# Edge scores of one attention layer scattered to two tables in turn, and weight products placed two slots later

**Profiler page.** The page is one execution under the profiler, slowest core; times in us unless marked ns, Lnnn a source line. Parts: engine busy times, 40 slices in busy tenths (PEclk is TensorE's granted clock), DMA queues, the critical chain, the costliest instruction groups (busy, mean ns, idle before and its releaser), DMA issues. The chain is left out here.

```text
span 4202.1 us, 44730 instructions
## 1 busy us (share of the span) xinstructions
PE 3077.1 (73%) x13806; PEld 1909.2 (45%) x13923; DVE 1780.7 (42%) x3617; ACT 1276.9 (30%) x2024; POOL 1227.6 (29%) x1150
## 2 busy tenths in 40 slices
PE   5655465467687778753788578888959998879995
PEld 3322232154354444433455244864545555546663
DVE  4577777674355555536464331741220002221111
ACT  0233333251376667621143111730213301000000
POOL 0477777500466667620042001410100000000001
PEclk9876767688799899885889788999979998889998
DMA  7567666542567767634411110011025301044622
GB/s 301 173 191 206 190 194 194 162 163 87 172 203 206 214 199 201 206 108 139 158 39 39 37 68 19 29 49 42 28 78 186 120 5 64 1 173 186 231 108 75
DMA packets 155384, 550.85 MB, mean 131 GB/s; under 512 B 44306, under 2 KB 46738, under 8 KB 149492
## 3 DMA queue, kind: packets, MB, share of 16 engines
q0 software_dynamic: 66864, 275.66, 22.5%
q1 hardware_dynamic: 88388, 273.44, 18.4%
HBM read 558.38 MB, written 61.41 MB: 147 GB/s over the span
## 5 line engine op out<-in xcount | busy, mean ns | idle before, releaser
L797 PE MATMUL psum<-from_hot,to_hot 128*128 128x512 bf16 x2283 | 804.8, 443 | 366.0 <-DVE from_hot L732 357.3
L797 PEld LDWEIGHTS psum<-from_hot,to_hot 128*128 128x128 bf16 x2400 | 265.0, 110 | 874.1 <-issue 511.3
L799 PE MATMUL psum<-from_hot,to_hot 128*128 128x128 bf16 x2400 | 584.1, 243 | 97.1 <-DVE from_hot L732 86.6
L784 ACT ACTIVATE to_hot<-distance,ones 128x640 bf16<-128x640 f16 x480 | 397.5, 828 | 644.7 <-PE psum L799 637.6
L562 PE MATMUL psum<-weights,HT 128*128 128x384 f32 (+7 forms) x1800 | 569.2, 478 | 29.8 <-DVEq L586 14.5
L726 DVE TENSOR_TENSOR summed<-source_rows,target_rows 128x776 f32<-128x776 f32 (+1 forms) x320 | 308.5, 964 | 455.7 <-DMA target_rows<-to_rows,to_row 454.9
L693 POOL DMA_INDIRECT source_rows<-from_rows,from_row x320 | 325.9, 1019 | 492.1 <-POOLq L523 395.2
L562 PEld LDWEIGHTS psum<-weights,HT 128*128 128x128 f32 x1800 | 339.6, 203 | 257.8 <-issue 69.6
L781 ACT ACTIVATE distance<-iota,minus_to 128x640 f16<-128x640 f16 x480 | 390.0, 812 | 184.0 <-PEq L523 183.9
L701 POOL DMA_INDIRECT grid<-score,cell x320 | 341.8, 1068 | 250.0 <-DMA grid<-score,cell 134.3
L892 POOL TENSOR_SCALAR sum_t<-broad,scores 128x640 f32<-128x640 f32 x95 | 181.3, 1915 | 734.6 <-POOLq L1430 633.5
(11 more groups left out here) (355 smaller groups left out, 3842.4 us busy)
## 6 DMA issues: line engine op xcount, KB each, us to landing
gate<-in_L_ffn_w_gate SPq DMA_DIRECT2D x18, 2304.0 KB, 8.4
up<-in_L_ffn_w_up SPq DMA_DIRECT2D x18, 2304.0 KB, 14.6
down<-in_L_ffn_w_down SPq DMA_DIRECT2D x18, 2304.0 KB, 19.7
wl<-in_L_ffn_Wl SPq DMA_DIRECT2D x16, 1536.0 KB, 7.5
weights<-in_L_gnn_W SPq DMA_DIRECT2D x8, 2304.0 KB
log_t<-log_counts SPq DMA_DIRECT2D x50, 320.0 KB, 3.2
weights_turned<-in_L_gnn_W_turned SPq DMA_DIRECT2D x36, 384.0 KB, 4.4
grid<-zeros SPq DMA_DIRECT2D x4, 3200.0 KB, 24.0
```

The lines of the kernel that those rows point to most:

```text
L784: nc.scalar.activation(to_hot[:, j % HOTS], distance[:, j % 2], ACT.Relu, bias=m.ones[:, 0:1], scale=-1.0).then_inc(to_ready.sem, 1)
L797: nc.tensor.matmul(wide(t), rows, from_hot[:, slot, 0:512], start=first, stop=last)
L799: ins = nc.tensor.matmul(narrow(t), rows, from_hot[:, slot, 512:NP], start=first and t % 4 == 0, stop=last and t % 4 == 3 or last and t == ...
```

**Timings so far.**

| | us |
|---|---|
| median of 3 runs (4208.56 to 4219.72) | 4218.82 |
| the profiled execution's own time | 4203.81 |
| its span | 4202.1 |
| edge stage of the 8-head layer, first gather to last scatter | 143 to about 812 |
| end of the table filling, about | 106 |
| edge stage of the 1-head layer | 1081 to 1830 |
| one VectorE addition of two 128 x 776 f32 tiles (L726), mean | 0.964 |
| TensorE busy | 3077.1 (73%) |
| VectorE busy | 1780.7 (42%) |
| GpSimd busy | 1227.6 (29%) |

**Reference program.**

```python
def gatv2(x, src, dst, Ws, bs, Wd, bd, attn):
    H, D = attn.shape
    fs = (x @ Ws + bs).reshape(-1, H, D)
    fd = (x @ Wd + bd).reshape(-1, H, D)
    e = jax.nn.leaky_relu(fs[src] + fd[dst], 0.2)
    logits = jnp.einsum('ehd,hd->eh', e, attn)
    m = jax.ops.segment_max(logits, dst, num_segments=N)
    ex = jnp.exp(logits - m[dst])
    denom = jax.ops.segment_sum(ex, dst, num_segments=N)
    alpha = ex / denom[dst]
    out = jax.ops.segment_sum(alpha[:, :, None] * fs[src], dst, num_segments=N)
    return jax.nn.elu(out)
```

**Change tried.** The one-head layer's table becomes two tables, filled with -1e30 in place of zeros from a second filler tile of 160 columns; the zero filler shrinks from 800 to 640 columns. Scatters go to the tables in turn, and one waits for the scatter two before it. The attention block loads both tables and takes their elementwise maximum on VectorE, once for each of the five row tiles. The 8-head layer keeps one table. The list of weight pieces that TensorE places between its count products gets four empty places at its head; the list is dealt out evenly over up to 19 places in each pass.

```diff
-    m.zeros = one("zeros", [P, 800], F32)
+    m.zeros = one("zeros", [P, 640], F32)
+    m.floor = one("floor", [P, 160], F32)
...
         self.pieces = [piece for n, (v, _) in enumerate(self.items) for piece in [(n, k) for k in range(v.kk)] + [None] * 3]
+        self.pieces = [None] * 4 + self.pieces
...
-        for table in (m.grid, m.grid1, m.tokens):
+        sp.wait_ge(m.c["floor_ready"].sem, m.c["floor_ready"].at(1))
+        for table, filled in ((m.grid, m.zeros), (m.grid1[0], m.floor), (m.grid1[1], m.floor), (m.tokens, m.zeros)):
...
                 def scatter(n):
                     pool.wait_ge(scored.sem, scored.at(n + 1))
-                    if n:
-                        pool.wait_ge(scattered.sem, scattered.at(16 * n))
+                    k = n % G
+                    if n >= G:
+                        pool.wait_ge(scattered[k].sem, scattered[k].at(16 * (n // G)))
                     nc.gpsimd.indirect_dma_start(
-                        out=grid, out_offset=bass.IndirectOffsetOnAxis(ap=m.cell[:, n:n + 1], axis=0),
-                        in_=score[:, n % U], in_offset=None).then_inc(scattered.sem, 16)
+                        out=grids[k], out_offset=bass.IndirectOffsetOnAxis(ap=m.cell[:, n:n + 1], axis=0),
+                        in_=score[:, n % U], in_offset=None).then_inc(scattered[k].sem, 16)
...
-                    if grid is not None:
-                        sp.dma_start(cells[:, t % 2], grid.rearrange("(d s) h -> d s h", s=NP)[rows]).then_inc(c.sem, 16)
+                    for k in range(G):
+                        sp.dma_start(cells[k][:, t % 2], grids[k].rearrange("(d s) h -> d s h", s=NP)[rows]).then_inc(c.sem, 16)
...
+                        if G == 2:
+                            steps.then(nc.vector.tensor_tensor(cells[0][:, t % 2], cells[0][:, t % 2], cells[1][:, t % 2], ALU.max))
...
-                grid = m.grid if heads == 8 else m.grid1
+                grids = [m.grid] if heads == 8 else m.grid1
```

More of the change, by code:

```diff
@@ L90 @@
     "first_expert", "rows_loaded_b",
-    "counts_out", "coef_loaded", "turned_loaded", "merged_ready", "merged_placed", "zeros_out",
+    "counts_out", "coef_loaded", "turned_loaded", "merged_ready", "merged_placed", "zeros_out", "floor_ready",
 ]
-POOL_DMA_COUNTERS = [f"pair_{j}" for j in range(8)] + ["scattered", "bias_out", "sent", "fetched", "made_out", "made_out_b"]
+POOL_DMA_COUNTERS = [f"pair_{j}" for j in range(8)] + ["scattered_a", "scattered_b", "bias_out", "sent", "fetched", "made_out", "made_out_b"]
 class Memory:
@@ L166, in _ @@
                 steps = Steps(dve, m.c["dve_step"])
+                nc.vector.memset(m.floor[:], MASK).then_inc(m.c["floor_ready"].sem, 1)
                 nc.vector.memset(m.eps5[:], 1e-5)
@@ L493, in clear_tables @@
         m = self.m
-        for table in (m.grid, m.grid1, m.tokens):
+        sp.wait_ge(m.c["floor_ready"].sem, m.c["floor_ready"].at(1))
+        for table, filled in ((m.grid, m.zeros), (m.grid1[0], m.floor), (m.grid1[1], m.floor), (m.tokens, m.zeros)):
             table = table.rearrange("(p r) h -> p (r h)", p=P)
-            n = max(n for n in range(1, m.zeros.shape[1] + 1) if table.shape[1] % n == 0)
+            n = max(n for n in range(1, filled.shape[1] + 1) if table.shape[1] % n == 0)
             for k in range(0, table.shape[1], 8 * n):
                 to = table[:, k:min(k + 8 * n, table.shape[1])].rearrange("p (r n) -> p r n", n=n)
-                sp.dma_start(to, m.zeros[:, 0:n].unsqueeze(1).to_broadcast(list(to.shape))).then_inc(m.c["zeros_out"].sem, 16)
+                sp.dma_start(to, filled[:, 0:n].unsqueeze(1).to_broadcast(list(to.shape))).then_inc(m.c["zeros_out"].sem, 16)
                 m.clearing += 1
@@ L640, in run, with edge_scores @@
             placed.close(J)
-def edge_scores(nc, m, coef, heads, grid, passes, saves, vectors, spare):
+def edge_scores(nc, m, coef, heads, grids, passes, saves, vectors, spare):
     W = D + heads
@@ L674, in edge_scores @@
         landed = [m.c[f"pair_{j}"] for j in range(U)]
-        scored, scattered = m.c["score_ready"], m.c["scattered"]
+        scored, scattered = m.c["score_ready"], [m.c[k] for k in ("scattered_a", "scattered_b")[:len(grids)]]
+        G = len(grids)
         to_ready, from_ready, hots_used, counted, emptied = (
@@ L711, in _ @@
                         scatter(n - LAG)
-                pool.wait_ge(scattered.sem, scattered.at(16 * ET))
+                for slot in scattered:
+                    pool.wait_ge(slot.sem, slot.at(16 * ET // G))
             @block.vector
@@ L836, in edge_scores @@
             c.close(32 * TURNS)
-        scattered.close(16 * ET)
+        for c in scattered:
+            c.close(16 * ET // G)
         scored.close(ET), far.close(2 * C * ET)
@@ L844, in edge_scores, with attend @@
             params.close(16)
-def attend(nc, m, relations, heads, width, values, out, grid=None, broad=None, near=None, logs=()):
+def attend(nc, m, relations, heads, width, values, out, grids=None, broad=None, near=None, logs=()):
     R, Hn = relations, heads
@@ L860, in attend @@
         log = sb("log_t", [P, 2, R, NP], F32)
-        cells = sb("cells", [P, 2, NP, Hn], F32) if grid is not None else None
+        G = 0 if grids is None else len(grids)
+        cells = [sb(f"cells{k}", [P, 2, NP, Hn], F32) for k in range(G)]
         total = sb("sum_t", [P, 2, R, NP], F32)
@@ L878, in _ @@
                         sp.dma_start(log[:, t % 2, r], m.logs[logs[r]][rows]).then_inc(c.sem, 16)
-                    if grid is not None:
-                        sp.dma_start(cells[:, t % 2], grid.rearrange("(d s) h -> d s h", s=NP)[rows]).then_inc(c.sem, 16)
+                    for k in range(G):
+                        sp.dma_start(cells[k][:, t % 2], grids[k].rearrange("(d s) h -> d s h", s=NP)[rows]).then_inc(c.sem, 16)
             pool_part = R if R == 1 else R - 1
-            if grid is None:
+            if not G:
                 @block.gpsimd
@@ L903, in scores @@
                     if h == 0:
-                        n = (R + (grid is not None)) * 16 * (t // 2 + 1)
+                        n = (R + G) * 16 * (t // 2 + 1)
                         dve.wait_ge(load[t % 2].sem, load[t % 2].at(n))
+                        if G == 2:
+                            steps.then(nc.vector.tensor_tensor(cells[0][:, t % 2], cells[0][:, t % 2], cells[1][:, t % 2], ALU.max))
                     if u >= 2:
                         dve.wait_ge(p_ready.sem, p_ready.at(u - 1))
-                    if grid is None:
+                    if not G:
                         dve.wait_ge(s_ready.sem, s_ready.at(u + 1))
@@ L915, in scores @@
                     for r in range(R):
-                        part = cells[:, t % 2, :, h] if grid is not None else total[:, s, r]
+                        part = cells[0][:, t % 2, :, h] if G else total[:, s, r]
                         ins = nc.vector.tensor_tensor_reduce(out=score[:, s, r], in0=part, in1=log[:, t % 2, r], scale=1.0,
@@ L1037, in attend @@
         U = T * Hn
-        per = (R + (grid is not None)) * 16
+        per = (R + G) * 16
         load[0].close(per * ((T + 1) // 2)), load[1].close(per * (T // 2))
@@ L1132, in gat_v2_block @@
                     projection.run(m.HT, clear=(layer == 0))
-                grid = m.grid if heads == 8 else m.grid1
+                grids = [m.grid] if heads == 8 else m.grid1
                 passes, saves = ((0,), (3,)) if layer == 0 else ((1, 2), (0, 1, 2))
-                edge_scores(nc, m, coef, heads, grid, passes, saves, score_vectors(g, f"edges_{layer + 1}"), out)
+                edge_scores(nc, m, coef, heads, grids, passes, saves, score_vectors(g, f"edges_{layer + 1}"), out)
                 if layer == 0:
                     log_counts(nc, m, 3)
-                attend(nc, m, 1, heads, D // heads, [fs], out, grid=grid, logs=(3,))
+                attend(nc, m, 1, heads, D // heads, [fs], out, grids=grids, logs=(3,))
         elu_rows(nc, m, out)
@@ L2432, in gnn_ffn_kernel @@
         m.grid = nc.dram_tensor("grid", (NP * NP, 8), F32).ap()
-        m.grid1 = nc.dram_tensor("grid1", (NP * NP, 1), F32).ap()
+        m.grid1 = [nc.dram_tensor(f"grid1_{k}", (NP * NP, 1), F32).ap() for k in range(2)]
         m.logs = nc.dram_tensor("log_counts", (4, NP, NP), F32).ap()
```

**After the run.** New time over old: 0.9842, so faster.

| | before | after |
|---|---|---|
| median, us | 4219.27 (4 runs, 4208.56 to 4220.13) | 4146.18 (4 runs, 4137.32 to 4150.51) |
| the profiled execution's span | 4202.1 | 4148.8 |
| one-head edge stage: first source gather | 1080.9 | 1098.4 |
| its last source gather | 1807.1 | 1758.1 |
| first load of the attention block behind it | 1843.8 | 1785.9 |

The ratio is 0.9842, with a 95% interval of 0.9820 to 0.9863: about 67 us less, between 58 and 76.

What follows compares the result with a forecast made beforehand. The prediction took GpSimd's three indirect issues a tile to bound the one-head edge stage. Its terms, 57 + 14 - 3 = 68 us less, gave 4151 us from 4218.8; it predicted 4153 us, 4128 to 4185.

Steps and rivals of the forecast that it cites:

- GpSimd sets the pace, and the wait goes almost wholly.: One-head edge stage: GpSimd's issues set the pace; nearly all the scatter's wait for the one before goes, 76 us.
- Three quarters of the wait come through, because TensorE becomes the slower engine: 57 us.: One-head edge stage: TensorE's 80 us in 100 become about 90, so three quarters of the removed wait count, 57 us.
- 3.9 us a tile for GpSimd alone: One-head edge stage: GpSimd alone would need about 3.9 us a tile without the scatter's wait, from 4.7 us a tile.
- The weight products two places later give 14 us.: First weight products: two places later, some 35 us, the operand is there, removing GpSimd's 14.4 us wait; gives 14 us.
- The maximum and the second load cost 2 to 4 us.: Added: a VectorE maximum for each of five row tiles, mostly hidden behind TensorE, and a second table load, 2 to 4 us.
- Filling the tables costs nothing.: Before the first gather: filling the second table costs nothing, since filling ends at about 106 us and that gather starts at 143.
- the 20 us by which smaller filling descriptors might have delayed that stage: Part of the slower case: smaller filling descriptors delay the first stage's row stores by some 20 us.
- The other side: Slower case: full DMA queues cause the scatter's wait, gathers land later, the operand's wait only moves; 4235 us, slower 0.03.
- the forecast sum of 68 us: Whole kernel: 57 + 14 - 3 = 68 us less, 4151 us from 4218.8.

**Why the time fell by 67 us, and what of the forecast held.**

The main cause is shown: in the one-head edge stage GpSimd's three indirect issues a tile set the pace, and each scatter waited for the one before it to land. With a second table, and so a second scatter in flight, the wait for landed scatters went from 84.9 to 9.7 us. The two tables alone brought the kernel to 4165.9 us from 4208.7 (ratio 0.9894). With both tables and the later weight products, but one scatter in flight, it took 4199.3 (ratio 0.9979, against 0.9842 with two in flight), and the wait stood at 73.7 us. The second cause is a stall early in the stage: TensorE waited 26.4 us for the operand of the first weight products, and at the end of that GpSimd waited 14.4 us for scores. Placing these products later, alone, brought 4190.7 us from 4208.7 (ratio 0.9962).

**GpSimd sets the pace, and the wait goes almost wholly.** Right. The forecast put the wait at 76 us. It measured 84.9 and 75 of it went.

**Three quarters of the wait come through, because TensorE becomes the slower engine: 57 us.** The size was too high by some 14 us, though inside the measured interval, and the reason was wrong. The two tables alone took 43 us off the median (26 to 64), and 43 off the time from first to last gather. The forecast had TensorE's busy share go from 80% to 90%. Between 1200 and 1700 us it stayed at 80% (80.0 before, 80.2 after, 82.1 in a second profiled execution): it had more to do in the same time, but its granted clock, which steps between 1.2 and 2.4 GHz, stood at 0.95 of full speed in the mean and not at 0.90. In its place, GpSimd's issues became longer, 3.28 us a tile and not 3.15, which gave back 20 us (14 in the second profiled execution). An issue that starts while VectorE runs an instruction with two SBUF operands ends about 0.84 us after that instruction. From 1150 to 1755 us 109 of 400 issues started so before the change, and 208 of 432 after it. With both tables but one scatter in flight the issues took 502 us in all, as short as before (504), and with two 524. With the second operands taken from PSUM, the issues fell to 0.95 to 0.99 us in the mean and the gathers of the stage to 604.9 us from 654.0, at a time of 4096.2 us against 4142.7 for the changed kernel (TensorE had one matmul in ten less in that run). The Trainium skill, GPSIMD Engine Reference, Key points, says that GpSimd shares its SBUF interfaces with VectorE and contends with its instructions of two SBUF inputs. These traces agree: 202 of 208 issues that started under one ended within 0.05 us of its end plus 0.81 to 0.85 us.

The forecast's 3.9 us a tile for GpSimd alone does not follow from its own figures: 750 us less 76, over 160 tiles, is 4.2. It measured 4.20, with the waits for scores gone too and the issues longer. Its rise of TensorE to 90% goes with the 4.2 and not with the 3.9.

**Leaving the source one-hot matrices out** was the first guess at what lengthens the issues. It fell: 653.6 us for the gathers and a scatter's mean of 1.22 us, no shorter than the 1.18 with them. Those instructions leave the issues nearly alone: the 44 that start under one take at most 1.14 us.

**The weight products two places later give 14 us.** Right in kind, a little small. The change alone gave 16 us by its ratio, between 8 and 24. TensorE comes to these products 28 us later, not some 35, and the operand is there by then. The forecast took GpSimd's longest wait for scores, 14.4 us; over the stage these waits fell from 22.5 to 3.0 us with the later products alone.

**The maximum and the second load cost 2 to 4 us.** Right: in the attention block behind the stage it is 21.1 us from first load to first output row in place of 18.2. The two were not tried apart.

**Filling the tables costs nothing.** Held: the first gather of the 8-head stage starts at 142.9 us, before at 143.0. So the 20 us by which smaller filling descriptors might have delayed that stage did not come either.

**What the forecast left out** is the end of the stage. Five scatters follow the last gather with little between them, before the change 2.9 us apart, and once 5.5, where a long addition of VectorE held an issue up. Then, from the end of the last issue to the next block's first load, it was 14.2 us (1829.64 to 1843.79; with the later weight products alone 1813.40 to 1827.58, again 14.2), though the last store of counts had landed 5.8 us after its issue, at 1834.6. With two in flight, the last issue ends at 1770.24 and the store is issued at 1779.9, and the next block starts 6.0 us after the store, not 15.0, as in all five profiled executions with two scatters in flight. That is 9 us. What happens in the 14.2 us is not seen in these traces and was not tried; it is no fixed time, as with both tables and no source one-hot matrices the next block started 13.8 us after the last issue.

**The other side,** that full DMA queues hold the scatter and a gather's landing would be later by what the wait gave, did not happen. The median from issue to landing of a gather in the stage went from 4.1 to 4.2 us (source rows) and from 4.6 to 4.7 (target rows), and the queues carried more when issues came faster.

In sum: 99 us of waits gone, 20 back in longer issues and 2 in gaps make GpSimd's part of the stage 77 us shorter. The next block loads 75 us earlier in the stage's time, and its maximum and second load take 3 back. That is 72 us by the two profiles from the stage's first gather on, and 67 (58 to 76) by the timed ratio. The 5 us between them, and whether the change costs something ahead of the stage, are open. That the forecast sum of 68 us met the 67 is partly luck: it had the tables too high by 14 us and the placing a little low, and the 43 us of the tables hold 9 us at the end of the stage that it did not count.

**What to carry to other kernels.**

When an engine issues DMAs one by one, look first whether it waits for a transfer of its own to land. A second destination, with a semaphore of its own, costs a second load and one maximum here (3 us) and takes away 75 us of waits. Then expect the issuing engine to meet new neighbours: the sum of an engine's instructions at their mean length from a trace with waits can be too low (3.15 us a tile here, then 3.28), as an instruction that used to start in a quiet moment may now start under a VectorE instruction that holds it up. Where GpSimd issues in a stage set the pace, it is worth a try to have VectorE's long instructions read one of their two operands from PSUM. Here that gave 46 us more, in a kernel whose PSUM operand was a constant and whose result was not the true one. And a product that waits for a late operand is worth placing later in an in-order queue: while it stands there, all that comes behind it waits too.

**What the runs showed of the hardware.**

- A GpSimd indirect issue takes 0.95 us (target gather), 0.97 (source gather) or 0.99 (scatter) when nothing is in its way. One that starts under a VectorE instruction with two SBUF operands ends 0.8 to 0.9 us after that instruction's end; under an addition of 3.5 us it took up to 3.6 us. One already under way when such an instruction starts keeps its length (118 cases, at most 0.04 us more). VectorE's own sum did not become longer (a median of 0.96 us before and after).
- The same VectorE instructions with their second operand a constant in PSUM have no such effect: none of 193 issues that started under one took more than 0.99 us.
- A scatter of 128 scores with nothing else in flight lets the next one start 1.92 us after its own issue has ended. At the end of the stage, where scatters follow one another, they start 2.9 us apart.
